# Normalised rows through DRAM, masked queries written by ACT, second norm on ACT

**Trace summary.** How to read it: one execution, slowest core, us unless ns; L and a number is a source line. 1 busy time by engine, 2 the same in 40 slices (tenths; PEclk the granted TensorE clock), 3 DMA queues, 4 the chain that set the end, 5 groups by cost and what they waited for, 6 DMA issues and landing times.

```text
span 916.1 us, 22380 instructions
## 1 busy us (share of the span) xinstructions
PE 794.8 (87%) x8130; PEld 498.4 (54%) x8130; DVE 743.8 (81%) x2009; ACT 433.7 (47%) x929; POOL 522.4 (57%) x698
## 2 busy tenths in 40 slices
PE   3777888785989898989989998989898989989895
PEld 2656656573555465545555555555555645555553
DVE  1488888886698888888888898888888888888775
ACT  3388888833344343434443434444443434343441
POOL 4146676656366564657574655556565557574642
PEclk9799999995899997999999999999997999999998
DMA  9111122102000000000101000000000000000000
GB/s 271 37 32 52 48 58 56 51 24 58 1 13 25 13 25 13 25 12 25 32 6 36 12 25 13 25 12 25 13 25 12 25 13 25 20 17 25 2 13 12
DMA packets 31580, 28.10 MB, mean 31 GB/s; under 512 B 1360, under 2 KB 25968, under 8 KB 31472
## 3 DMA queue, kind: packets, MB, share of 16 engines
q1 hardware_dynamic: 29696, 20.98, 8.5%
q10 hardware_dynamic: 1776, 5.70, 2.0%
HBM read 18.29 MB, written 8.39 MB: 29 GB/s over the span
## 4 chain that ended last, share of the span: by engine, by line
PE 57%; POOL 13%; DVE 11%; issue 10%; ACT 8%; DMA 0%; POOLq 0%; DVEq 0%; ACTq 0%
PE bank L1211 11%; PE bank L1114 10%; POOL t L1450 6%; PE bank L1088 5%; PE bank L1159 5%; PE bank L1139 4%; PE bank L1153 4%; POOL pat L1419 3%; DVE acc L1664 3%; PE bank L1126 2%; DVE ms L1548 2%; PE bank L1169 2%; PE bank L1219 2%; ACT kTm L694 2%; DVE pT L853 2%
## 5 line engine op out<-in xcount | busy, mean ns | idle before, releaser
L1419 POOL TENSOR_SCALAR_AFFINE_SELECT pat<-pat 128x512 f32<-128x512 f32 x256 | 207.1, 834 | 206.1 <-ACT pat L1333 206.0
L1333 ACT ACTIVATE pat<-bank 128x512 f32<-128x512 f32 x256 | 138.8, 593 | 176.1 <-PE bank L1114 173.6
L1664 DVE SCALAR_TENSOR_TENSOR acc<-bank,w,acc 128x128 f32<-128x128 f32 x448 | 156.8, 350 | 24.6 <-PE bank L1211 10.9
L1211 PE MATMUL bank<-mexp,y1T 128*128 128x512 f32 x256 | 158.5, 704 | 8.3 <-DVE acc L1664 8.3
L1114 PE MATMUL bank<-qm,b_kT 32*32 32x512 f32 (+3 forms) x2048 | 145.5, 447 | 13.7 <-ACT pat L1333 12.0
L1211 PEld LDWEIGHTS bank<-mexp,y1T 128*128 128x128 f32 x256 | 43.3, 206 | 73.8 <-issue 32.9
L1351 ACT ACTIVATE zT<-bank 128x128 f32<-128x128 f32 x64 | 17.7, 277 | 131.3 <-PE bank L1159 131.3
L1153 PEld LDWEIGHTS bank<-fqT,state 128*128 128x128 f32 x480 | 64.2, 199 | 28.0 <-issue 27.9
L1159 PE MATMUL bank<-pat,vm 128*32 128x128 f32 x2048 | 70.0, 278 | 0.0
L1139 PEld LDWEIGHTS bank<-qkv,fk 128*128 128x128 f32 x480 | 61.5, 200 | 7.7 <-issue 7.7
L1139 PE MATMUL bank<-qkv,fk 128*128 128x128 f32 x480 | 64.2, 283 | 0.0
(11 more groups left out here) (152 smaller groups left out, 1594.5 us busy)
## 6 DMA issues: line engine op xcount, KB each, us to landing
xs<-x_dram SPq DMA_DIRECT2D x16, 256.0 KB
y_scratch<-y SPq DMA_DIRECT2D x16, 256.0 KB
b_xs<-x_dram SPq DMA_DIRECT2D x16, 256.0 KB, 3.2
b_y<-y_scratch SPq DMA_DIRECT2D x16, 256.0 KB, 2.8
out_dram<-outs SPq DMA_DIRECT2D x16, 256.0 KB, 2.4
w1T<-w1T_dram ACTq DMA_DIRECT2D x4, 512.0 KB, 11.7
w<-w_dram ACTq DMA_DIRECT2D x4, 512.0 KB, 13.2
pack_weights<-pack_weights_dram ACTq DMA_DIRECT2D x1, 634.0 KB, 7.8
```

Of the source, the lines that this page charges most:

```text
L1211: nc.tensor.matmul(to[:], y1T[b.parity][:, c * P:(c + 1) * P], mexp[:, half * 512:(half + 1) * 512], start=True, stop=True)\
L1333: nc.scalar.activation(pat[c % 2][:, g * GA:(g + 1) * GA, :].rearrange("p j q -> p (j q)"), S_BANKS[k][:], ACT.Square, scale=1.0 / DA).the ...
L1419: nc.gpsimd.affine_select(out=heads, in_=heads, compare_op=ALU.is_ge, fill=zero, base=0, pattern=[[0, GA], [1, P]], channel_multiplier=-1) ...
L1664: nc.vector.scalar_tensor_tensor(out=acc[e % 2][:, c, :], in0=src[:, k * D:(k + 1) * D], scalar=w[b.parity][:, c, e:e + 1], in1=prior, op0 ...
```

**Starting point.**

| what | value |
|---|---|
| median of the runs | 917.5 us |
| the profiled execution: its own time, its span | 917.81 us, 916.1 us |
| busy share of the span: PE, DVE, POOL, ACT | 87%, 81%, 57%, 47% |
| mean granted TensorE clock | 0.931 of full speed |
| chain that ended last: PE, POOL, DVE, issue, ACT | 57%, 13%, 11%, 10%, 8% |
| from 400 to 860 us, DVE, mean of one: `b_xn` (L1533), `qm` (L1574), `z` (L1686) | 497, 479, 342 ns |
| a copy of 128x512 by ACT from PSUM: plain (`b_xT`, L1283), with a bias per row (`qT`, L690) | 0.60, 0.69 us |
| a copy of 128x128 by ACT from PSUM: plain (`zT`, L1351), four with bias and scale per row (`yn`, L722) | 0.28, 1.50 us |
| at the end, `z` on DVE, four together (L1686) | 1.11 us |
| `b_xs` and `out_dram` transfers, median from issue to landing | 3.2, 2.4 us |

**Computes.**

```python
xn = layernorm(x)                              # x: 16 x 512 x 128, float32
out = x + attention(xn) + ffn(xn)

def attention(x):                              # 16 heads of 8, over the 512 positions
    q, k, v = (split(x @ W.T + b) for W, b in ((Wq, bq), (Wk, bk), (Wv, bv)))
    q, k = rope(rmsnorm(q)), rope(rmsnorm(k))
    pattern = square(einsum('bqhd,bkhd->bhqk', q, k) / 8) * causal
    return x + einsum('bhqk,bkhd->bqhd', pattern, v) @ Wo.T

def ffn(x):                                    # softmax attention over the 16 rows, then experts
    y1 = ln(x + mha(x), ln1_g, ln1_b)
    return ln(y1 + moe(y1), ln2_g, ln2_b)      # top-1 of 8 experts, with a capacity
```

**Patch.**

1. The first phase double-buffers its normalised rows `xn` and stores each batch's in DRAM. The second phase loads them, and no longer computes statistics and rows itself (`dve_stats`, `pool_rstd` and `dve_xn` are gone).
2. The four masked copies `qm` of the transposed queries are written by ACT straight from PSUM. Before, ACT copied the transposed queries once to `b_qT`, and DVE made the four masked copies from there. The bank of turn `q'` counts as moved when all four are written.
3. The second norm is applied by ACT with a scale and a bias per row. POOL computes the bias in two further small operations.

```diff
+    t["xn"] = nc.dram_tensor("xn_scratch", (LB, NS, D), F32, kind="Internal").ap()
...
+        for o in range(NB - 2, NB):
+            soft.store_xn(Batch(0, o))
         for o in two:
             squared.load_x(Batch(0, o))
+        soft.all_xn_stored()
+        for o in two:
+            squared.load_xn(Batch(0, o))
...
         s13, s14, s15, s16 = after_loop
-        squared.dve_stats(b0)
         soft.dve_step(s13)
-        squared.dve_xn(b0)
         soft.dve_step(s14)
...
+    def store_xn(b):
+        sp.wait_ge(s["xn"].sem, s["xn"].by(b))
+        sp.dma_start(nv[b.number], xn[b.parity][:].rearrange("p t d -> p (t d)")).then_inc(xn_stored[b.parity], 16)
...
     def norm(b):
         act.wait_ge(s["nb"].sem, s["nb"].by(b))
         act.wait_ge(s["xT_full"].sem, s["xT_full"].by(b.prev()))
+        if b.number >= 2:
+            act.wait_ge(xn_stored[b.parity], 16 * (b.number // 2))
...
-    MOVED = {"xT'": ("xT", 1, 1), "q'": ("qT", 1, 1), ...
+    MOVED = {"xT'": ("xT", 1, 1), "q'": ("qm", GA, 1), ...
...
+    def load_xn(b):
+        if not (isinstance(b.i, int) and b.number < 2):
+            sp.wait_ge(s["xxn"].sem, s["xxn"].by(b.prev().prev()))
+            sp.wait_ge(s["xT"].sem, s["xT"].by(b.prev().prev()))
+        sp.dma_start(xn[b.parity][:], nv[b.number]).then_inc(xn_loaded[b.parity], 16)
...
     def pe_xT(b, turn):
-        pe.wait_ge(s["xn"].sem, s["xn"].by(b))
+        pe.wait_ge(xn_loaded[b.parity], 16 * (b.number // 2 + 1))
...
-    def act_qT(b, turn):
+    def act_qm(b, turn):
         act.wait_ge(passed, turn.full)
-        act.wait_ge(s["qm"].sem, s["qm"].by(b.prev()))
-        nc.scalar.activation(qT[:], turn.to[:], ACT.Copy).then_inc(s["qT"].sem, 1)
+        act.wait_ge(s["s_full"].sem, s["s_full"].by(b.prev().prev()))
+        for j in range(GA):
+            nc.scalar.activation(qm[b.parity][:, j, :], turn.to[:], ACT.Copy, scale=jmask[:, j:j + 1]).then_inc(s["qm"].sem, 1)
...
+    def act_norm2(b):
+        act.wait_ge(s["nb2"].sem, s["nb2"].by(b))
+        act.wait_ge(s["zg"].sem, s["zg"].by(b.prev()))
+        for c in range(TT):
+            nc.scalar.activation(z[:, c, :], acc[0][:, c, :], ACT.Identity, bias=nb2[:, c:c + 1],
+                                 scale=rstd2[:, c:c + 1]).then_inc(s["z2"].sem, 1)
...
     def act_body(b, names, before=True, begun=False):
...
         act_wT(b, T("wT"))
+        if before:
+            act_norm2(b.prev())
         if not begun:
             act_square(b, 1, 0)
...
             act_double(n)
-            act_qT(n, T("q'"))
+            act_qm(n, T("q'"))
             act_kT(n, T("k'"))
...
     def pool_rstd2(b):
...
+        nc.gpsimd.tensor_tensor(mr2[:], mv2[:, :, 0], rstd2[:], ALU.mult).then_inc(s["mr2"].sem, 1)
+        pool.wait_ge(s["mr2"].sem, s["mr2"].by(b))
+        nc.gpsimd.tensor_tensor(nb2[:], none[:], mr2[:], ALU.subtract).then_inc(s["nb2"].sem, 1)
...
     def dve_body(b, names, before=True, more=True, begun=False):
...
-        if more and not begun:
-            dve_xn(n)
         if before:
             dve_stats2(p)
...
-        if before:
-            dve_norm2(p)
         dve_expert(b, 0, 0, T("y0a"))
...
-        if more == 2:
-            dve_stats(n.next())
...
         dve_expert(b, 3, 0, T("y3a"))
-        if more:
-            dve_qm(n)
         dve_expert(b, 3, 1, T("y3b"))
```

More of the change, by code:

```diff
@@ L108, in build @@
 def build(nc, t):
+    t = dict(t)
+    t["xn"] = nc.dram_tensor("xn_scratch", (LB, NS, D), F32, kind="Internal").ap()
     ctx = ExitStack()
@@ L180, in _ @@
             soft.load(Batch(0, o))
+            soft.store_xn(Batch(0, o - 2))
         for i in range(NB // 2 - 3):
@@ L183, in _ @@
                 soft.load(Batch(i, o + 6))
+                soft.store_xn(Batch(i, o + 4))
                 soft.store(Batch(i, o))
+        for o in range(NB - 2, NB):
+            soft.store_xn(Batch(0, o))
         for o in two:
             squared.load_x(Batch(0, o))
+        soft.all_xn_stored()
+        for o in two:
+            squared.load_xn(Batch(0, o))
         for o in range(NB - 6, NB - 2):
@@ L196, in _ @@
                 squared.load_x(Batch(i, o + 2))
+                squared.load_xn(Batch(i, o + 2))
                 squared.load_y1(Batch(i, o + 2))
@@ L278, in _ @@
         squared.act_double(b0)
-        squared.act_qT(b0, T("q'"))
+        squared.act_qm(b0, T("q'"))
         squared.act_kT(b0, T("k'"))
@@ L289, in _ @@
         soft.memory_free(act)
-        squared.act_body(b0, TURNS, begun=True)
+        squared.act_body(b0, TURNS, before=False, begun=True)
         for i in range(LASTB - 1):
@@ L296, in _ @@
         squared.act_body(Batch(LASTB, 1), LAST)
+        squared.act_norm2(Batch(LASTB, 1))
     @block.gpsimd
@@ L314, in _ @@
         s13, s14, s15, s16 = after_loop
-        squared.pool_rstd(b0)
         soft.pool_step(s13)
@@ L324, in _ @@
         squared.pool_res(b0)
-        squared.pool_rstd(Batch(0, 1))
         soft.front_free(pool)
@@ L334, in _ @@
         squared.pool_body(Batch(LASTB, -1), zero)
-        squared.pool_body(Batch(LASTB, 0), zero, more=1)
+        squared.pool_body(Batch(LASTB, 0), zero)
         last_b = Batch(LASTB, 1)
-        squared.pool_body(last_b, zero, more=0)
+        squared.pool_body(last_b, zero, more=False)
         squared.pool_rstd2(last_b)
@@ L377, in _ @@
         squared.dve_rope(b0)
-        squared.dve_qm(b0)
-        squared.dve_stats(Batch(0, 1))
         soft.front_free(dve)
@@ L382, in _ @@
         squared.dve_fk(b0, 0)
-        squared.dve_xn(Batch(0, 1))
         squared.dve_fk(b0, 1)
@@ L393, in _ @@
         squared.dve_body(Batch(LASTB, -1), TURNS)
-        squared.dve_body(Batch(LASTB, 0), TURNS, more=1)
+        squared.dve_body(Batch(LASTB, 0), TURNS)
         last_b = Batch(LASTB, 1)
-        squared.dve_body(last_b, LAST, more=0)
+        squared.dve_body(last_b, LAST, more=False)
         squared.dve_ym(last_b, Turn(last_b, LAST, "bias"))
@@ L399, in _ @@
         squared.dve_stats2(last_b)
-        squared.dve_norm2(last_b)
         squared.dve_out(last_b)
@@ L537, in softmax_attention @@
         m[k] for k in ("ident", "ipT", "opT", "bcol", "pbcol", "ln", "mhalf", "lneps", "blockmask"))
-    x, y1_dram = t["x"], t["y1"]
+    x, y1_dram, xn_dram = t["x"], t["y1"], t["xn"]
     sb, sem = m["sb"], m["sem"]
@@ L551, in softmax_attention @@
     nb = sb("nb", [P, TT])
-    xn = sb("xn", [P, TT, D])
+    xn = [sb(f"xn{i}", [P, TT, D]) for i in two]
     xT = [sb(f"xT{i}", [P, TT * P]) for i in two]
@@ L577, in softmax_attention @@
     stored = [Signal(sem(f"a_y1_stored{i}"), 0) for i in two]
+    xn_stored = [sem(f"a_xn_stored{i}") for i in two]
     zeroed = sig("a_zeroed")
@@ L586, in softmax_attention @@
     yv = y1_dram.rearrange("l (g n t) d -> g n l (t d)", t=TT, n=8)
+    nv = xn_dram.rearrange("l (g n t) d -> g n l (t d)", t=TT, n=8)
     B_XT, B_Q, B_K, B_V, B_S, B_O, B_Y = *bank[0:6], bank[6:8]
@@ L597, in load, with all_xn_stored @@
         sp.dma_start(xs[b.parity][:].rearrange("p t d -> p (t d)"), xv[b.number]).then_inc(x_loaded[b.parity].sem, 16)
+    def store_xn(b):
+        sp.wait_ge(s["xn"].sem, s["xn"].by(b))
+        sp.dma_start(nv[b.number], xn[b.parity][:].rearrange("p t d -> p (t d)")).then_inc(xn_stored[b.parity], 16)
+    def all_xn_stored():
+        for o in two:
+            sp.wait_ge(xn_stored[o], 16 * (NB // 2))
     def store(b):
@@ L612, in turn_x @@
         for c in range(TT):
-            last = nc.tensor.transpose(B_XT[:, c * P:(c + 1) * P], xn[:, c, :], ident[:])
+            last = nc.tensor.transpose(B_XT[:, c * P:(c + 1) * P], xn[b.parity][:, c, :], ident[:])
         last.then_inc(s["xT_full"].sem, 1)
@@ L713, in norm @@
         act.wait_ge(s["xT_full"].sem, s["xT_full"].by(b.prev()))
+        if b.number >= 2:
+            act.wait_ge(xn_stored[b.parity], 16 * (b.number // 2))
         for c in range(TT):
-            nc.scalar.activation(xn[:, c, :], xs[b.parity][:, c, :], ACT.Identity, bias=nb[:, c:c + 1],
+            nc.scalar.activation(xn[b.parity][:, c, :], xs[b.parity][:, c, :], ACT.Identity, bias=nb[:, c:c + 1],
                                  scale=rstd[:, c:c + 1]).then_inc(s["xn"].sem, 1)
@@ L902, in softmax_attention @@
     phase.store = store
+    phase.store_xn = store_xn
+    phase.all_xn_stored = all_xn_stored
     phase.all_stored = all_stored
@@ L939, in squared_attention_and_experts @@
     upper, ones, first, mhalf, lneps, eps, carry = (m[k] for k in ("upper", "ones", "first", "mhalf", "lneps", "eps", "carry"))
-    x, y1_dram, out = t["x"], t["y1"], t["out"]
+    x, xn_dram, y1_dram, out = t["x"], t["xn"], t["y1"], t["out"]
     H2 = 2 * HA
@@ L964, in squared_attention_and_experts @@
     qr = sb("qr", [P, TT, 2 * D])
-    qT = sb("b_qT", [P, TT * P])
     qm = [sb(f"qm{i}", [P, GA, TT * P]) for i in two]
@@ L971, in squared_attention_and_experts @@
     xs = [sb(f"b_xs{i}", [P, TT, D]) for i in two]
```

(47 more changed lines are left out.)

**Forecast.** The prediction took PE to bound the steady part of the second phase (busy 622 of 671 us). It added 4.5 us for the bank, 1 at the end and 1 at the seam: 6.5 us, so 924 us, range 913 to 933.

**Effect.** New time over old: 1.0247, so slower.

The changed kernel takes 942.4 us (four runs, 936.7 to 944.5) against 918.6 us on the same chip: a ratio of 1.0247, 95% interval 1.0213 to 1.0282. It is 24 us slower. The prediction said 924 us.

A forecast was written before the change was run, and what follows sets the result against it.

The forecast's parts named there:

- The second norm on ACT comes about when DVE's came, so zero: Second phase: ACT's norm waits for POOL's bias, results come about when DVE's came; zero inside the phase, about 1 us at the end.
- The bank makes `y3b` 0.2 to 0.6 us later: Every second-phase batch: four masked copies by ACT free the bank of `q'` later; 3 to 9 us in 15 batches, say 4.5.
- About 1 us at the very end: End of the kernel: second norm costs about 1 us, from two POOL operations and 1.5 against 1.1 us.
- The rows reach PE about 2 us later at the seam, in all 1 us: Seam between phases: store and load of 2.4 and 3.2 us, partly given back by 3 us DVE saves; 1 us counted.
- DVE's 6 us less per batch bring almost nothing: Second-phase batches: some 6 us of DVE work goes beside the chain to `qr`; DVE then waits for PE, almost no gain.
- The strongest way to the other side: Steady part: DVE's small waits hold PE back; 0.6 us a batch back, bank no obstacle: 909 us; faster by over 0.5%: 0.17.

**Why the prediction was wrong.**

**The main cause.** The change puts ACT in front of PE at two places of every batch, and PE bounds the batch. The larger part is the second norm on ACT, which was counted as nothing inside the phase: with the masked copies put back on DVE and the norm left on ACT, the kernel took 1.42% longer than before (935.9 us against 923.1, interval 1.04 to 1.80%). The smaller is the PSUM bank of the transposed queries, held by four masked copies (2.40 us) instead of one copy (0.58 us): with the norm put back on DVE and the copies left on ACT it took 0.47% longer (0.15 to 0.79%). With both left on ACT it is 2.47%, the 24 us. With both put back, and only the rows still going through DRAM, the kernel took 920.9 us against 920.5 before, ratio 0.9998.

At full TensorE clock the two rank the other way, which shows the waits but not what they cost the whole kernel. There a batch takes 41.5 to 41.6 us before and 43.02 us with the whole change, measured with otherwise useless matmuls that hold the clock up. Of the 1.4 to 1.5 us, 0.94 are the bank: with the same four copies made by ACT from SBUF, after a plain copy that frees the bank, the batch took 42.08 us. The other 0.5 us are the norm: with both the norm and the copies back on DVE it took 41.60 us.

**"The second norm on ACT comes about when DVE's came, so zero": the step that failed.** It was forecast at 1 us, all of it at the very end, and measured at 13 us by itself. The step asked only who waits for the norm's result, not what stands behind it in its new engine's queue. There stand the squares of the scores. ACT waited 1.47 us for POOL's bias and worked 1.65 us on the norm, and the squares that followed released their bank so late that sixteen score matmuls took 1.36 us instead of 1.07. Nor did it ask who must wait until the norm has read its source: DVE's first sum of the batch overwrites it, and before that sum DVE stood up to 3.3 us in 14 batches. In the last batch of the changed kernel PE even stood 1.79 us for the squares. From the last `qr` to the end it was 56.0 to 57.8 us in the four profiles with the norm on ACT, and 51.8 to 54.1 us in the four with it on DVE. Fifteen times 0.5 us and these 4 us make 11 to 12 of the 13. Whether POOL's two further operations or the longer work (1.65 us instead of 1.11) weigh more in it was not tried.

**"The bank makes `y3b` 0.2 to 0.6 us later": right mechanism, and its size depends on the clock.** The prediction named this wait and the length of the copies (0.60 us each, as measured). It took PE's side from a batch in which the clock was at 0.60 and PE itself came late to `y3b`. In a batch at full clock before, `y3b` started 4.7 us after DVE began `qr`; in the changed kernel the last masked copy ended 5.5 us after it, and the next chain of matmuls began 0.95 us later than before. So the term was 0.3 us a batch and is 0.95 at full clock. But in most batches the clock is low at that place and hides the wait (with the copies on ACT and the norm on DVE, PE waited for them 4 times in the long stretch): alone the bank cost 0.47% of the kernel, 4 us, where 4.5 were forecast. Beside the norm, taking the copies off ACT gave back 1.0 point (2.47 to 1.42%), some 10 us.

**"About 1 us at the very end": right.** From POOL's first operation on the last variances to the last sum it is 4.9 us instead of 3.8 (934.38 to 939.27 us after, 908.78 to 912.59 us before): two POOL operations more, and a norm of 1.65 instead of 1.11 us. But this term left out the 1.79 us for which PE stood before the squares of the last batch.

**"The rows reach PE about 2 us later at the seam, in all 1 us": wrong in the place.** The first transposes of the second phase did come 3.5 us later (191.01 against 187.55 us), but PE was 4.9 us late already at the last batch of the first phase, and 3.4 us at the third batch; the seam itself was shorter than before. Why is open. Of the 3.4 us at the third batch, 1.8 are there at PE's first transposes (13.64 against 11.89 us), and in the profiles of the five other kernels that send the rows through DRAM the third batch begins only 0.2 to 2.2 us later than before. With the rows through DRAM alone the whole kernel took no longer.

**"DVE's 6 us less per batch bring almost nothing": right.** They were 5 us (32.2 us busy per batch instead of 37.2). In the changed kernel DVE is busy for 70% of the span instead of 81%, and with the rows through DRAM alone, where DVE saved 34 us in the batches, the time stayed.

**The sum.** 6.5 us were forecast, 24 measured. Of the terms 4.5 + 1 + 1, the bank was worth 4 us by itself and the norm, end included, 13; the rows cost nothing. That leaves some 6 us that only both together cost, and the intervals of the three ratios together allow about as much, so whether the two really cost more together is open. In one profiled execution each, the 14 batches from 260 us on took 43.10 us on average before, 43.60 with the bank alone, 43.85 with the norm alone and 44.41 with the whole change, which nearly adds up (0.50 + 0.75 against 1.31). Batches with a clock of 0.92 or lower are 2 of the 14 before, 5, 7 and 12. Priced at full clock alone (15 x 0.94 for the bank, 15 x 0.5 for the norm, 4 at the end) the sum is 25; that it meets the measured 24 is luck, since the bank by itself cost 4 us and not 14.

**The strongest way to the other side** was DVE holding PE back in small waits. The kernel with the rows alone through DRAM gave DVE room and got nothing.

**What to carry to other kernels.**

When work moves to an idle engine, ask three things: until when it holds its source (four copies held the PSUM bank for 2.40 us instead of 0.58; one copy to SBUF first frees it), what stands behind it in the new queue, and who waits for that. An engine that is 47% busy is not free at the moment that counts. Where the clock or another state changes from batch to batch, the fastest batch of the trace has the least slack and shows a new wait most plainly; what the wait costs the kernel depends on how many batches are like it, so take the price from a run with that part alone.

**What the runs showed of the hardware.**

In 13 of the 14 batches from 260 us on, TensorE's clock falls to its lower level (0.50 in the rows, 1.2 GHz) in the kernel before, within about 2 us of the end of an idle wait of 1.8 us. Three matmuls of 128x256 that fill the wait kept it up over the whole batch in 9 of them: the granted clock of the long stretch rose from 0.95 to 0.98, and the kernel became 1.9% faster with more work in it, 904.9 us. The Trainium skill, "TensorE: Matmul & The Clock Gate", Part 1, says that the clock is gated by how busy the engine has been and takes only these two levels; the rows agree.

The same page of the Trainium skill, under "Terms", puts the penalty at the low time times (1 - 1/2). For the kernel before that fits: 2 x 0.03 x 671 = 40 us less low time would give 20 us, an estimate by that rule, and the run gave 17 (1.9% of 923). For the changed kernel it doesn't: the clock rose from 0.92 to 0.97, which is 67 us less low time and by the same estimate would give 34 us, and the ratio went from 1.0247 to 1.0111, which is 12 us. Part of the gap shows in the rows: PE's waits for ACT's masked copies, 1.6 us in all without the three matmuls, were 11.2 us with them, since the slow matmuls no longer covered them. In this kernel, low clock on a stretch with a wait behind it cost less than its length says, and its cure gave back less.

Of what keeps the low stretch at over 6 us in most batches of the changed kernel, against 3 to 4 in most of the batches before, nothing is settled here.
